# A graph-convolution kernel: the bias moves from a matmul per output into the buffer of the skip connection, filled by an accumulating DMA

### What is the reference?

```python
xw   = einsum('bcnt,dc->bdnt', x, W_w) + W_b
x_in = transpose(xw, (0, 3, 2, 1));  h = x_in.sum(axis=1)
e    = h @ a_vec[:c] + transpose(h @ a_vec[c:], (0, 2, 1))
adj1 = softmax(relu(einsum('btnc,mc->bnm', x_in, memory) * scale))
adj2 = softmax(relu(einsum('bnc,bmc->bnm', h, h) * scale))
adj  = softmax(e * cw + (stack([adj1, adj2], -1) @ fc_w[0] + fc_b[0]) * cwa)
adj  = adj * (mask of the 409 largest of each row of 512)
xh   = einsum('bcnt,bnm->bcmt', xw, adj)
xh   = einsum('bcnt,cd->bdnt', xh, theta)
out  = einsum('bcnt,dc->bdnt', xh, conv_w) + conv_b
return out * emb + x
```

### What was edited?

The bias matmul and the column sums go. Once a batch TensorE sums pb against the adjacency (12 matmuls), and DVE makes bias_e = (sum + conv_b) * emb. For each step ACT copies bias_e into both halves of x_nat, POOL issues a DMA that adds x onto it, and POOL's add takes the buffer as before. The scaling loses the addition of conv_b. MAKE, SEARCH and MASK start some units later. Core of the diff:

```diff
-MAKE = [1, 3, 22, 25]
-SEARCH = [11, 11, 34, 34]
-MASK = [33, 34, 56, 57]
+MAKE = [5, 7, 24, 27]
+SEARCH = [15, 15, 37, 37]
+MASK = [36, 37, 58, 59]
...
-            def load_x(g):
-                if g < STEPS:
-                    if g >= XN:
-                        sp.wait_ge(row_done, 2 * (g - XN + 1))
-                    sp.dma_start(x_nat[:, g % XN, :, :], x_flat[g]).then_inc(xn_landed[g % XN], 16)
...
-                        pe.wait_ge(colsum_split, a)
+                        pe.wait_ge(bias_ready, a)
...
-            def sum_columns(b):
+            def sum_bias(b):
...
-                sums = ps_adj[0:3 * Q, 1, :]
                 for i in range(NT):
-                    nc.tensor.matmul(sums, chosen_r[:, :], adj_hi[:, b % 2, i, :], start=i == 0, stop=False)
-                    last = nc.tensor.matmul(sums, chosen_r[:, :], adj_lo[:, b % 2, i, :], start=False, stop=i == NT - 1)
-                last.then_inc(colsum_done, 1)
+                    hi, lo = adj_hi[:, b % 2, i, :], adj_lo[:, b % 2, i, :]
+                    nc.tensor.matmul(ps_adj[:, 1, :], pb_split[:, 0, :], hi, start=i == 0, stop=False)
+                    nc.tensor.matmul(ps_adj[:, 1, :], pb_split[:, 0, :], lo, start=False, stop=False)
+                    last = nc.tensor.matmul(ps_adj[:, 1, :], pb_split[:, 1, :], hi, start=False, stop=i == NT - 1)
+                last.then_inc(bias_done, 1)
...
-                    nc.tensor.matmul(o, p_split[:, 0, :], y_lo[:, g % YB, s, :], start=False, stop=False)
-                    last = nc.tensor.matmul(o, pb_parts[:, :], colsum[:, b % 2, :], start=False, stop=True)
+                    last = nc.tensor.matmul(o, p_split[:, 0, :], y_lo[:, g % YB, s, :], start=False, stop=True)
...
+            def set_bias(g):
+                act.wait_ge(bias_ready, g // PAIRS + 1)
+                if g >= XN:
+                    act.wait_ge(row_done, 2 * (g - XN + 1))
+                nc.scalar.copy(x_nat[:, g % XN, :, :], bias_e[:, (g // PAIRS) % 2, None, :].to_broadcast([P, 2, N])).then_inc(xb_set, 1)
...
                 if g >= 1:
                     split_y(g - 1)
-                if g < STEPS:
-                    if u == 2:
-                        take_colsum(b)
+                    set_bias(g - 1)
+                if g < STEPS:
                     side(b + 1, b + 2, u)
                     split_x(g + 2)
...
+            def load_x(g):
+                pool.wait_ge(xb_set, g + 1)
+                nc.gpsimd.dma_start(x_nat[:, g % XN, :, :], x_flat[g], accum_op=ALU.add).then_inc(xb_landed[g % XN], 16)
+
             def add_skip(g):
-                pool.wait_ge(xn_landed[g % XN], 16 * (g // XN + 1))
+                pool.wait_ge(xb_landed[g % XN], 16 * (g // XN + 1))
                 pool.wait_ge(scaled_ready, g + 1)
...
                     split_x(g + 2)
+                if 1 <= g <= STEPS:
+                    load_x(g - 1)
+                if g < STEPS:
                     side(b + 1, u + 1)
...
+            def make_bias(b):
+                dve.wait_ge(bias_done, b + 1)
+                if b >= 2:
+                    dve.wait_ge(xb_set, PAIRS * (b - 1))
+                V.scalar_tensor_tensor(bias_e[:, b % 2, :], ps_adj[:, 1, :], cb_sb[:, 0:1], emb_sb[:, :], ALU.add, ALU.mult).then_inc(bias_ready, 1)
...
-                V.scalar_tensor_tensor(o_sb[:, g % OB, :, :], ps_out[:, :, :], cb_sb[:, 0:1], emb_sb[:, None, :].to_broadcast([P, 2, N]), ALU.add, ALU.mult).then_inc(scaled_ready, 1)
+                V.tensor_tensor(o_sb[:, g % OB, :, :], ps_out[:, :, :], emb_sb[:, None, :].to_broadcast([P, 2, N]), ALU.mult).then_inc(scaled_ready, 1)
```

More of the change, by code:

```diff
@@ L35 @@
 MARK = -2.0
-Q = 32
-MAKE = [1, 3, 22, 25]
-SEARCH = [11, 11, 34, 34]
-MASK = [33, 34, 56, 57]
+MAKE = [5, 7, 24, 27]
+SEARCH = [15, 15, 37, 37]
+MASK = [36, 37, 58, 59]
 PROJECT_H, PROJECT_WH = 57, 59
@@ L92, in build @@
         p_split = sb("p_split", [P, 2, P], F32R)
[L93 to L96, removed]
+        pb_split = sb("pb_split", [P, 2, P], F32R)
+        bias_e = sb("bias_e", [P, 2, N])
         pb_row = sb("pb_row", [P, P])
@@ L119, in build @@
         xt_landed = [sem(f"xt_landed{i}") for i in range(XT)]
-        xn_landed = [sem(f"xn_landed{i}") for i in range(XN)]
+        xb_set = sem("xb_set")
+        xb_landed = [sem(f"xb_landed{i}") for i in range(XN)]
         staged = [sem(f"staged{i}") for i in range(STAGE)]
@@ L131, in build @@
         summed = sem("summed")
-        chosen_set = sem("chosen_set")
         pre = sem("pre")
         pre_sb = sem("pre_sb")
-        colsum_done = sem("colsum_done")
-        colsum_hi = sem("colsum_hi")
-        colsum_split = sem("colsum_split")
+        bias_done = sem("bias_done")
+        bias_ready = sem("bias_ready")
         h_ps = sem("h_ps")
@@ L177, in _ @@
         def _(sp):
-            x_flat = x.rearrange("b q c k n -> (b q) c k n")
             xt_flat = xt.rearrange("b q p k i c -> (b q) p k i c")
@@ L232, in _ @@
                 load_xt(g + 4)
-                load_x(g)
                 if g < STEPS:
@@ L251, in _ @@
             pe.wait_ge(pre_sb, 7)
-            pe.wait_ge(chosen_set, 3)
             def project_h(r):
@@ L318, in sum_columns @@
                     pe.wait_ge(relu_done, B * NT)
-                sums = ps_adj[0:3 * Q, 1, :]
                 for i in range(NT):
-                    nc.tensor.matmul(sums, chosen_r[:, :], adj_hi[:, b % 2, i, :], start=i == 0, stop=False)
-                    last = nc.tensor.matmul(sums, chosen_r[:, :], adj_lo[:, b % 2, i, :], start=False, stop=i == NT - 1)
-                last.then_inc(colsum_done, 1)
+                    hi, lo = adj_hi[:, b % 2, i, :], adj_lo[:, b % 2, i, :]
[3 more added lines that the diff above has]
+                last.then_inc(bias_done, 1)
             def channel_mix(g):
-                b = g // PAIRS
                 pe.wait_ge(yl_ready, g + 1)
@@ L329, in channel_mix @@
                     pe.wait_ge(scaled_ready, g)
-                if g % PAIRS == 0:
-                    pe.wait_ge(colsum_split, b + 1)
                 for s in range(2):
@@ L350, in _ @@
                     if u == 0:
-                        sum_columns(b)
+                        sum_bias(b)
                 if g >= 2:
@@ L368, in _ @@
             act.wait_ge(pre_sb, 4)
-            nc.scalar.copy(pb_parts[:, :], pb_row[0:3 * Q, :]).then_inc(pre_sb, 1)
+            nc.scalar.copy(pb_split[:, 0, :], pb_row[:, :]).then_inc(pre_sb, 1)
             act.wait_ge(pre_sb, 7)
@@ L414, in high_adj @@
                 nc.scalar.copy(adj_hi[:, a % 2, i, :], prob[:, i, :]).then_inc(ahi_ready, 1)
-            def take_colsum(b):
-                act.wait_ge(colsum_done, b + 1)
-                nc.scalar.copy(colsum[:, b % 2, :], ps_adj[0:3 * Q, 1, :]).then_inc(colsum_hi, 1)
             def side(a, r, u):
@@ L471, in _ @@
         def _(pool):
+            x_flat = x.rearrange("b q c k n -> (b q) c k n")
             def add_logits(a, i):
@@ L508, in _ @@
             V = nc.vector
[L509 to L513, removed]
             steps = [0]
@@ L640, in _ @@
             V.tensor_tensor(p_split[:, 1, :], pT[:, :], p_split[:, 0, :], ALU.subtract).then_inc(pre_sb, 1)
-            low = slice(2 * Q, 3 * Q)
-            V.tensor_tensor(pb_parts[low, :], pb_row[low, :], pb_parts[low, :], ALU.subtract).then_inc(pre_sb, 1)
+            V.tensor_tensor(pb_split[:, 1, :], pb_row[:, :], pb_split[:, 0, :], ALU.subtract).then_inc(pre_sb, 1)
             take_wh1(0)
@@ L653, in _ @@
                 if g < STEPS and u == 2:
-                    split_colsum(b)
+                    make_bias(b)
                 if g < STEPS:
```

### What did one profiled run look like?

The page is one execution under the profiler, slowest core; times in us unless marked ns, Lnnn a source line. Parts: engine busy times, 40 slices in busy tenths (PEclk is TensorE's granted clock), DMA queues, the critical chain, the costliest instruction groups (busy, mean ns, idle before and its releaser), DMA issues.

```text
span 2186.3 us, 24253 instructions
## 1 busy us (share of the span) xinstructions
PE 2045.7 (94%) x8612; PEld 1626.0 (74%) x8612; DVE 1659.0 (76%) x2421; ACT 685.5 (31%) x863; POOL 1377.7 (63%) x1060
## 2 busy tenths in 40 slices
PE   0839999999999999999999999999999999999998
PEld 0317778787787878877787878878788778888886
DVE  7696999489985999679994999859996678733333
ACT  0214332333333332233323333233422433232221
POOL 0104677676775766666676767657666667766665
PEclk9979999999999999999999999999999999999999
DMA  9744879777885878868797778858786566666664
GB/s 354 254 166 161 292 250 314 234 251 257 290 300 185 304 247 302 270 210 294 240 319 231 259 265 287 300 176 306 245 303 212 178 204 223 206 211 221 211 222 154
DMA packets 150071, 541.36 MB, mean 248 GB/s; under 512 B 17088, under 2 KB 17600, under 8 KB 149952
## 3 DMA queue, kind: packets, MB, share of 16 engines
q1 hardware_dynamic: 149952, 539.82, 73.1%
HBM read 405.54 MB, written 134.22 MB: 247 GB/s over the span
## 4 chain that ended last, share of the span: by engine, by line
PE 83%; DVE 13%; DMA 2%; issue 1%; ACT 1%; SPq 0%; POOL 0%; POOLq 0%; DVEq 0%
PE ps_y L308 20%; PE ps_y L309 19%; PE ps_y L310 19%; PE ps_out L334 5%; PE ps_out L337 5%; PE ps_out L335 5%; PE ps_out L336 5%; DVE rest L586 3%; DVE low L577 3%; DVE o_sb L635 2%; DMA stage<-x_time_dram 2%; DVE xs L530 1%; DVE y_lo L629 1%; PE ps_adj L283 1%; PE ps_adj L282 1%
## 5 line engine op out<-in xcount | busy, mean ns | idle before, releaser
L491 POOL TENSOR_TENSOR o_sb<-o_sb,x_nat 128x512 f32<-128x512 f32 x512 | 667.8, 1326 | 600.0 <-DVE o_sb L635 600.0
L308 PE MATMUL ps_y<-adj_hi,xt_hi 128*128 128x512 f32 x2048 | 818.2, 400 | 0.0
L309 PE MATMUL ps_y<-adj_lo,xt_hi 128*128 128x512 f32 x2048 | 800.6, 391 | 0.0
L310 PE MATMUL ps_y<-adj_hi,xt_lo 128*128 128x512 f32 x2048 | 800.4, 391 | 0.0
L485 POOL TENSOR_TENSOR xt_lo<-xt_in,xt_hi 128x512 fp32r<-128x512 f32 x512 | 679.9, 1350 | 148.6 <-ACT xt_hi L445 148.6
L635 DVE SCALAR_TENSOR_TENSOR o_sb<-ps_out,cb_sb,emb_sb 128x1024 f32<-128x1024 f32 x256 | 328.2, 1282 | 435.0 <-PE ps_out L337 432.5
L451 ACT CAST y_hi<-ps_y 128x1024 fp32r<-128x1024 f32 x256 | 259.5, 1013 | 950.6 <-PE ps_y L310 950.6
L308 PEld LDWEIGHTS ps_y<-adj_hi,xt_hi 128*128 128x128 f32 x2048 | 387.8, 189 | 90.8 <-issue 7.5
L309 PEld LDWEIGHTS ps_y<-adj_lo,xt_hi 128*128 128x128 f32 x2048 | 387.5, 189 | 90.3 <-issue 9.0
L310 PEld LDWEIGHTS ps_y<-adj_hi,xt_lo 128*128 128x128 f32 x2048 | 385.8, 188 | 82.8
L629 DVE TENSOR_TENSOR y_lo<-ps_y,y_hi 128x1024 fp32r<-128x1024 f32 x256 | 311.0, 1215 | 9.5 <-ACT y_hi L451 9.5
(11 more groups left out here) (73 smaller groups left out, 970.0 us busy)
## 6 DMA issues: line engine op xcount, KB each, us to landing
xt_in<-xt_dram SPq DMA_DIRECT2D x256, 512.0 KB, 5.7
x_nat<-x_dram SPq DMA_DIRECT2D x256, 512.0 KB, 4.1
out_dram<-o_sb SPq DMA_DIRECT2D x256, 512.0 KB, 6.2
stage<-x_time_dram SPq DMA_DIRECT2D x224, 512.0 KB, 5.8
stage<-x_dram SPq DMA_DIRECT2D x32, 512.0 KB, 4.5
cw_sb<-cw_dram SPq DMA_DIRECT2D x1, 1024.0 KB, 7.7
cwa_sb<-cwa_dram SPq DMA_DIRECT2D x1, 1024.0 KB, 9.9
memT_sb<-mem_t_dram SPq DMA_DIRECT2D x1, 256.0 KB, 5.7
```

The costliest lines, as they stand in the source:

```text
L308: nc.tensor.matmul(o, xt_hi[:, g % XS, s, i, :], hi, start=i == 0, stop=False)
L309: nc.tensor.matmul(o, xt_hi[:, g % XS, s, i, :], lo, start=False, stop=False)
L310: last = nc.tensor.matmul(o, xt_lo[:, g % XS, s, i, :], hi, start=False, stop=i == NT - 1)
L491: nc.gpsimd.tensor_tensor(o_sb[:, g % OB, s, :], o_sb[:, g % OB, s, :], x_nat[:, g % XN, s, :], ALU.add).then_inc(row_done, 1)
```

### How long did it take before?

| | before |
|---|---|
| time, median of 3 (lowest to highest) | 2187.91 us (2187.31 to 2190.47) |
| profiled execution: its time / its span | 2188.08 us / 2186.3 us |
| granted TensorE clock, mean | 0.983 |
| busy PE / DVE / ACT / POOL | 94% / 76% / 31% / 63% |
| chain that ended last: PE / DVE / DMA | 83% / 13% / 2% |
| DMA, share of 16 engines, GB/s | 73.1%, 248 GB/s |

### What happened to the run time?

Change in run time: -4.8%.

The changed kernel takes 2081.62 us (median; 2081.28 to 2084.72), the kernel before 2187.61 us beside it: ratio 0.9517, 95% interval 0.95 to 0.9533, so 106 us faster. The profiled execution took 2081.47 us with a span of 2079.7 us and a mean granted clock of 0.979.

What follows compares the result with a forecast made beforehand. TensorE was taken to bound the main loop: net 109 us off it, less 31 lost to DVE, plus 15 from the scores' wait, less 18 for POOL and DMA collisions, gave 75 us gained, 2113 us, range 2080 to 2225.

Steps and rivals of the forecast that it cites:

- new path for the bias: Main loop: four added bias matmuls a batch cost 7 us on TensorE; POOL and DMA collisions take off 18 us.
- colsum matmul off TensorE, less what DVE holds back: Main loop: 512 matmuls fewer on TensorE save 116 us, of which 31 us are lost to DVE.
- units moved, with the wait for the colsum: Scores' wait for the colsum, 21.4 us in all, should mostly go as MAKE starts four units later: some 15 us.
- the size of the matmul: Main loop, TensorE: a matmul starts about every 0.226 us, so 512 removed ones save 116 us.
- the place where DVE holds back: DVE's search for the smallest values: some 22 steps in each of 7 batches lose 31 us to DVE.
- collisions of POOL and DMA: Main loop: POOL has less than 1.7 us of a 6.8 us step left for issuing the DMA; 18 us taken off.
- The way to slower that the forecast named: Search: the add costs DMA engines twice a plain load, step DMA-bound at 7.8 us, near 2250 us; slower 0.29.

### Why the direction was right and the gain larger than forecast

The forecast was 2113 us, a gain of 75 us; the kernel gained 106 (2187.61 to 2081.62 us). The main cause is the one named: 512 mixing matmuls fewer on TensorE, the engine that set the pace. Taken out of the kernel before by itself, that matmul gave 104.7 us (2187.52 to 2082.86). The new path for the bias, with the units MAKE, SEARCH and MASK left where they were, then cost 22.5 us (to 2105.38). Moving the units then gave 23.8 us (to 2081.62); moved by themselves in the kernel before they gave 22.7 (to 2164.85).

| term | forecast, us | measured, us |
|---|---|---|
| colsum matmul off TensorE, less what DVE holds back | -116 + 31 = -85 | -104.7, alone in the kernel before |
| new path for the bias: copy, issue, accumulation, 32 more bias matmuls | +18 + 7 = +25 | +22.5, units not moved |
| units moved, with the wait for the colsum | -15 | -23.8 |
| sum | -75 | -106 |

The mechanism held; the sizes did not, and all three terms came out on the side of a larger gain. The one that missed most is the price of the matmul less what DVE takes back, 85 us against 104.7. It missed in two ways.

First, the size of the matmul. The forecast took 0.226 us for each, 0.45 us a step. Quiet steps of the last batch, which has no side work, went from 7.31 to 6.80 us, 0.51 a step or 130 us over 256. The 0.226 us came from counting the matmuls in windows, and such a count includes those that began before the window; by the quiet step the mean is 7.307 / 32 = 0.2283 us in the kernel before and 6.80 / 30 = 0.2267 in the changed one, and also in the kernel before once its colsum matmul is out. A full 128-row matmul put in its place in the changed kernel left the mean at 0.2267 us and the quiet step at 7.25 us. So the slower mean goes with that matmul, whose operands are 96 rows. The trace of the kernel before shows where: over ten steps of the last batch the starts lie 0.231 to 0.239 us apart from each 96-row matmul to the fourth start behind it, and 0.226 to 0.227 elsewhere. That is 0.053 us a step, 14 us in all; why, no run shows.

Second, the place where DVE holds back. Of 130 us, 25 were not collected. That is near the forecast's 31, but partly by luck, as much of it was lost in other places than the forecast gave: 154 steps (22 a batch) of DVE's search for the smallest values, with only 0.2 us of room each. The room was read from two windows of 30 us, at 97% busy. Over nine steps of the search in the fourth batch (18 to 26) DVE was busy 62.68 of 65.77 us, which leaves 0.34 us a step, and without the colsum matmul they took 61.96 us: 3.8 us came of the 9 x 0.51 = 4.6 that could. On average over the second to the sixth batch, 19 of the 22 steps of the search lost 0.8 us together. The other three, steps 12 to 14, in which rows of the next adjacency are made beside the search, gave none of their 1.5 us: in the fourth batch they took 28.20 us with and without the matmul, DVE busy in 28.06 of them. Another 1.7 of 2.5 us was lost in the first five steps of a batch, which the forecast did not count; what holds those, no run shows by itself. In the changed kernel the eight steps 11 to 18, in which rows 2 and 3 are made, gave nothing at all (66.71 us against 66.70 for the same work before), with TensorE at a mean granted clock of 0.95 there and waiting for DVE. That DVE's load holds these steps was shown by cutting its time sums of the changed kernel to 2 of 64 time steps: they fell to 60.98 us with the clock at 1.00, and the whole kernel to 2037.35 us.

The wait of TensorE's score matmuls (the first work for the next adjacency) for the column sums was sized right, 21.4 us, but the forecast counted 15 of them as recovered. Moving the units took the wait away entirely and was worth 22.7 us in the kernel before.

Of the new path's 22.5 us, ACT's copy, POOL's DMA issue and the accumulation are about half: the changed kernel with a plain load of x and no bias took 2070.14 us, 11.5 less. The forecast put 18 us on collisions of POOL and DMA. The two traces put the larger part of the 11.5 us on DVE: in the step in which DVE mixes row 2 of the next adjacency, two of its operations took 1.76 and 1.67 us in the fourth batch beside POOL's work, and 0.74 and 0.69 us with the plain load, when POOL was idle beside them; that step grew by 1.0 to 2.0 us in each of the second to the sixth batch. Whether POOL's issue or its wait for the transfer moved its work there, no run separates.

The way to slower that the forecast named, that the add costs the DMA engines twice a plain load, has its first half: 1.8 times the engine time per byte (5.28 against 2.91 us a MB), and 8.2 us from issue to landing where the plain load took 4.1. The second half, a DMA-bound step of 7.8 us at a share of 1.09, did not follow. The share did rise to 1.02 in the search, but the step there came to 7.07 us in the fourth batch, and to 6.86 us at the same share of 1.02 when DVE's sums were cut. In the last batch a transfer is issued 8.6 us before POOL's add of its buffer begins (2001.96 to 2010.59 us), a little more than the 8.2 us of landing. In other stages POOL waits for it, 116.0 us in all, of which little reaches the end, since copy, issue and accumulation together cost 11.5.

That POOL has to issue this transfer is what the Trainium skill says under "DMA: Bandwidth & Descriptors", section "SWDGE vs HWDGE vs iDMA": accumulation during a DMA is to be had from GpSimd only. The trace agrees in that the transfer stands in the software queue and takes 887 ns of POOL an issue.

### What carries over to other kernels?

Where one engine starts its work without a gap through a whole stage, price an instruction taken off it by the length of a quiet step with and without it, not by a count in a window; then ask, stage by stage, which engine has less room than that. Read that room over the whole stage, since the fullest window is not its mean, and expect the loss where the second engine's work bunches up. An accumulating DMA can take a constant term off the matrix engine for little, if it is issued early enough to hide a landing twice as long; look then at what the engine that issues it does beside the engine that has become the bound.

### What did the runs show of the hardware?

- The accumulating DMA into SBUF took 1.8 times the DMA engine time per byte of plain transfers, landed in 8.2 us for 512 KB (plain load 4.1), and cost POOL 887 ns an issue.
- A mean DMA share of 1.02, as the page counts it, was no limit here: the step still shortened from 7.07 to 6.86 us at that share when DVE's time sums were cut.
- With two matmuls of 96 rows among the 32 of a step, matmuls start every 0.2283 us on average, the longer gaps (0.231 to 0.239 us) lying from each of the two to the fourth start behind it; with that matmul out, or a 128-row one in its place, they start every 0.2267 us, the granted clock being 1.00 in each.
- DVE operations with two SBUF inputs stretch beside POOL's elementwise work. In the changed kernel (start us, duration us):

```profile
994.22 1.76 DVE L543 SCALAR_TENSOR_TENSOR work<-work,coef 128x512 f32<-128x512 f32 x1
996.01 1.67 DVE L544 TENSOR_TENSOR work<-work,cwa_sb 128x512 f32<-128x512 f32 x1
```

```profile
991.20 2.54 POOL L481 TENSOR_TENSOR o_sb<-o_sb,x_nat 128x512 f32<-128x512 f32 x2 [1.59 <-DMA x_nat<-x_dram]
993.71 3.42 POOL L471 TENSOR_TENSOR xt_lo<-xt_in,xt_hi 128x512 fp32r<-128x512 f32 x2
```

The two POOL subtractions take 2.55 us in the step before, here 3.42 us. With x loaded by a plain DMA, POOL is idle beside the same two DVE operations of the same batch, and they take 0.74 and 0.69 us. The Trainium skill's page "SBUF — State Buffer", section "SBUF: two separate sides", says that DVE operations with two SBUF inputs and GpSimd operations that read SBUF take turns on one port pair, each blocking the other. These rows agree.
